# Softplus as one ScalarE function, and a quarter of the C-weighted sums handed from VectorE to ScalarE and GpSimd

## The chip, the core and the metric

The kernel runs on one core of a Trainium2 chip. The core has five engines with an instruction stream each: TensorE (PE; its weight loads are listed apart as PEld), VectorE (DVE), ScalarE (ACT), GpSimd (POOL) and SyncE (SP), which here issues the DMAs. They meet only through semaphores. SBUF is the working memory of 128 partitions; PSUM is the memory that TensorE writes, and GpSimd is given only SBUF tensors in this kernel.

The metric is the device time of one execution in microseconds (us). The kernel before takes 2202.61 us, the median of 3 runs (2201.52 to 2203.44).

## The reference, cut to what matters

The input is 8 rows of 512 positions with 256 features. For each row: a layer norm, a bidirectional selective state space layer, a layer norm added to the row, then a gated feed-forward layer with a layer norm added again. The part that the change touches is the state space layer:

```python
def step(h, inp):                                   # 512 positions, 512 channels d, 16 states n
    x_t, dt_t, B_t, C_t = inp
    dA = jnp.exp(dt_t[:, :, None] * A[None])
    h = dA * h + (dt_t * x_t)[:, :, None] * B_t[:, None, :]
    y = jnp.einsum('bdn,bn->bd', h, C_t) + D * x_t
    return (h, y)

def _branch(x_in, z, conv_w, conv_b, xp_w, dt_w, dt_b, A_log, Dp):
    xc = _causal_conv_silu(x_in, conv_w, conv_b)
    dt, Bm, Cm = jnp.split(xc @ xp_w.T, [DT_RANK, DT_RANK + D_STATE], axis=-1)
    dt = jax.nn.softplus(dt @ dt_w.T + dt_b)
    return _ssm_scan(xc, dt, -jnp.exp(A_log), Bm, Cm, Dp, z)

xz = u @ in_proj_w.T
x_in, z = jnp.split(xz, 2, axis=-1)
y_fwd = _branch(x_in, z, ...)                       # and y_bwd on the row reversed, with its own weights
return (y_fwd + y_bwd) @ out_proj_w.T
```

## The kernel before, in words

All arithmetic is float32. Of a row's work the recurrence is the largest part: 2 directions times 16 states make 32 **steps**, and each step has 4 **slots**, one for each of the 4 tiles of 128 channels, so that a row has 128 slots (SLOTS). A slot's work is spread over the engines:

- ScalarE computes decay = exp(a_neg * dt) for one channel tile and all positions, in a ring of 4 PSUM banks (L524).
- GpSimd computes drive = dtx * B for two slots at once, in a ring of 8 slots in SBUF (L490). B of the step is one row of DRAM, spread over the partitions by a DMA that SyncE issues, into the ring b_wide of 4 buffers (L408).
- VectorE runs the recurrence over the positions for two slots in one scan instruction, and so writes h (L754).
- TensorE transposes h of a finished step, one 128-position tile t in each slot, into one of two PSUM buffers h_t (L618).
- VectorE adds h_t times C of that tile (one number for each position) to acc (L778). There are 4 tiles t, so that each step has 4 such sums, one step late.

The rest of a row (projections, convolution, skip term, gate, feed-forward) is cut in **pieces** that are laid between the slots. TensorE fills one of two PSUM banks (banks), and ScalarE or VectorE empties it. The function place() gives each piece its slot: PAIR_WORK bounds what TensorE is given in two slots, DT_GAP is the least distance between two dt pieces, and LAGS says how many slots later each of the other engines takes its part. The tail of a row (gate, out_proj, feed-forward) lies in the first 76 slots of the next row, and the head of the next row (in_proj to dt_fwd) in the last 50 of this one. Each engine walks through unit(row, slot) and behind it the pieces of that slot, in this order and no other. walk() writes out row 0 and row 7, and rows 1 to 6 are three rounds of a loop whose body holds two rows.

Softplus is put together of parts: ScalarE makes relu(v), exp(-|v|), 1 + exp(-|v|) and its logarithm (L585 to L591), VectorE makes a correction for the rounding of the sum (L836), GpSimd adds and subtracts (L368, L375) and multiplies dt by xc (L380). The 4 tiles of dt_fwd of row 0, ahead of the first scan, are done on VectorE instead of GpSimd.

ScalarE has one set of function tables active at a time. Exp and Ln are in one set and Silu in another. use_table() loads a set (a table load, ACT_TABLE_LOAD) where the next function isn't in the active one; every slot begins with Exp, so that each piece with Silu costs a load ahead of it and one behind.

## Time and profile before

| what | value |
|---|---|
| median of 3 runs | 2202.61 us |
| the profiled execution's own time | 2200.45 us |
| span of its trace | 2198.7 us |
| VectorE busy | 2087.9 us, 95% |
| TensorE busy (matmuls) | 1644.4 us, 75% |
| GpSimd busy | 1425.1 us, 65% |
| ScalarE busy | 1238.7 us, 56% |
| granted TensorE clock, mean | 0.869 |
| bytes moved by DMA | 86.73 MB, 39 GB/s |

The span runs from the first to the last instruction of the program; the profiled execution's own time is 1.75 us longer. Busy is the time in which an engine has an instruction under way. A group row gives a line of the code, its engine, operation and tensors (written<-read), the number of instructions, then their busy time in us and the mean duration of one in ns, then the engine's idle time ahead of them and what ended it. The granted clock is a share of 2.4 GHz.

### The profile page before, as it was taken

The page shows a single profiled execution, that of the slowest core. Times are in us where ns is not written, and L with a number is a line of the kernel's source. Part 1 is how long each engine was busy: PE and PEld are TensorE (multiplying, and loading weights), DVE is VectorE, ACT ScalarE, POOL GpSimd, SP SyncE. Part 2 cuts the span into 40 slices and gives each one's busy share as a digit, 9 for nine tenths or more (in the row PEclk, how much of TensorE's full clock was granted, in tenths as well). Part 3 has the DMA queues.
Part 4 walks back from the last instruction along what each step waited for, and adds up shares of the span by engine and source line. Part 5 has one row for each costly group of instructions (what it writes and reads, how often), then busy time and mean ns, then how long its engine had stood idle before and what let it go on. Part 6 is the DMA issues. An engine that isn't in the chain of part 4 may idle for free. (4 is left out here: it accounts for less than half of the span.)

```text
span 2198.7 us, 26220 instructions
## 1 busy us (share of the span) xinstructions
PE 1644.4 (75%) x6976; PEld 1010.8 (46%) x6976; DVE 2087.9 (95%) x2239; ACT 1238.7 (56%) x1908; POOL 1425.1 (65%) x704
## 2 busy tenths in 40 slices
PE   7768667787777877778777887777877787777557
PEld 2344454444544445454444545445454454544444
DVE  4999999999999999999999999999999999999983
ACT  3656745647555574645756476473756648464321
POOL 0686965867757676576857667567775867658630
PEclk9879868989988999789988898989998989979558
DMA  3111111011111111011110111101111110101100
GB/s 115 48 34 36 34 54 34 29 45 35 54 29 39 39 41 49 24 34 44 47 41 25 49 32 44 43 25 48 35 49 34 30 48 30 49 24 39 43 15 10
DMA packets 55601, 86.73 MB, mean 39 GB/s; under 512 B 7954, under 2 KB 21522, under 8 KB 55444
## 3 DMA queue, kind: packets, MB, share of 16 engines
q1 hardware_dynamic: 55444, 84.92, 12.7%
q8 instruction: 64, 1.05, 0.2%
q14 instruction: 93, 0.76, 0.1%
HBM read 80.18 MB, written 4.72 MB: 39 GB/s over the span
## 5 line engine op out<-in xcount | busy, mean ns | idle before, releaser
L490 POOL TENSOR_TENSOR drive<-dtx,b_wide 128x1024 f32<-128x1024 f32 x512 | 1204.8, 2360 | 501.6 <-DVE h L754 438.6
L754 DVE TENSOR_TENSOR_SCAN h<-decay,drive 128x1024 f32<-128x1024 f32 x512 | 1166.4, 2278 | 4.7 <-DVE decay L744 0.9
L524 ACT ACTIVATE decay<-dt,a_neg 128x511 f32<-128x511 f32 x1024 | 662.8, 680 | 674.4 <-DVE h L754 668.1
L618 PE MATMUL h_t<-ident,h 128*128 128x128 f32 x4096 | 688.9, 307 | 420.0 <-DVE acc L778 399.8
L618 PEld LDWEIGHTS h_t<-ident,h 128*128 128x128 f32 x4096 | 514.7, 156 | 784.8 <-DVE acc L778 488.7
L778 DVE SCALAR_TENSOR_TENSOR acc<-h_t,c_nat,acc 128x512 f32<-128x512 f32 x1020 | 705.5, 732 | 8.6 <-PE h_t L618 8.3
L656 PE MATMUL banks<-wide,conv_diag 128*128 128x512 f32 x512 | 252.4, 613 | 9.2 <-ACT xc L561 6.5
L368 POOL TENSOR_TENSOR sp_log<-sp_log,sp_relu 128x512 f32<-128x512 f32 x60 | 76.3, 1272 | 113.4 <-ACT sp_log L591 113.4
L656 PEld LDWEIGHTS banks<-wide,conv_diag 128*128 128x128 f32 x512 | 92.2, 198 | 92.7 <-issue 76.3
L375 POOL TENSOR_TENSOR dt<-sp_log,sp_w 128x512 f32<-128x512 f32 x60 | 76.0, 1267 | 74.2 <-issue 39.1
L656 PE MATMUL banks<-normed_t,w_up 128*128 128x512 f32 x192 | 110.6, 699 | 14.4 <-ACT wide L604 13.2
L656 PE MATMUL banks<-normed_t,w_gate 128*128 128x512 f32 x192 | 104.9, 665 | 13.5 <-ACT sp_e L586 12.7
L656 PE MATMUL banks<-w_down,wide 128*128 128x256 f32 x384 | 104.6, 424 | 9.5 <-DVE wide L877 6.1
L510 ACT ACT_TABLE_LOAD x83 | 106.5, 1283 | 1.5
L836 DVE SCALAR_TENSOR_TENSOR sp_w<-sp_w,sp_e 128x512 f32<-128x512 f32 x64 | 67.0, 1047 | 25.9 <-ACT sp_w L590 25.9
L656 PEld LDWEIGHTS banks<-w_down,wide 128*128 128x128 f32 x384 | 78.9, 215 | 25.2 <-issue 13.9
L656 PE MATMUL banks<-proj,w_dt 97*128 97x512 f32 x128 | 80.1, 712 | 12.9 <-ACT wide L604 8.9
L656 PE MATMUL banks<-w_in,normed_t 128*128 128x512 f32 x128 | 80.8, 744 | 9.6 <-DVE x L865 6.6
L656 PE MATMUL banks<-normed_t,w_in 128*128 128x512 f32 x128 | 78.8, 743 | 5.0 <-DVE x L865 4.2
L380 POOL TENSOR_TENSOR dtx<-dt,xc 128x512 f32<-128x512 f32 x60 | 76.4, 1273 | 0.9
L656 PE MATMUL banks<-skip_diag,xc 128*128 128x128 f32 x512 | 66.5, 285 | 0.0
L585 ACT ACTIVATE sp_relu<-banks 128x512 f32<-128x512 f32 x64 | 37.6, 588 | 51.2 <-POOL dt L375 34.2
(82 smaller groups left out, 1229.0 us busy)
## 6 DMA issues: line engine op xcount, KB each, us to landing
b_wide<-b_rows SPq DMA_DIRECT2D x256, 256.0 KB, 3.2
x<-in_u SPq DMA_DIRECT2D x16, 512.0 KB, 4.8
out<-x SPq DMA_DIRECT2D x16, 256.0 KB, 2.3
w_in<-in_in_proj_w SPq DMA_DIRECT2D x1, 1024.0 KB, 6.0
acc<-in_w_gate SPq DMA_DIRECT2D x1, 768.0 KB, 6.2
acc<-in_w_up SPq DMA_DIRECT2D x1, 768.0 KB, 7.7
h<-in_w_down SPq DMA_DIRECT2D x1, 768.0 KB, 9.2
w_out<-in_out_proj_w SPq DMA_DIRECT2D x1, 512.0 KB
```

The lines of the kernel that those rows point to most:

```text
L368: eng.tensor_tensor(sp_log[:, :], sp_log[:, :], sp_relu[:, :], ALU.add).then_inc(softplus_summed, 1)
L375: eng.tensor_tensor(dt[:, r, arg, :], sp_log[:, :], sp_w[:, :], ALU.subtract).then_inc(dt_made, 1)
L380: eng.tensor_tensor(dtx[:, r, arg, :], dt[:, r, arg, :], xc[:, r, arg, :], ALU.mult).then_inc(dtx_made, 1)
L490: pool.tensor_tensor(drive[:, at:at + 2, :], dtx[:, r, j:j + 2, :], b_wide[:, step % RING, :].unsqueeze(1).broadcast_to([P, 2, L]), ALU.mu ...
L510: act.preload_act_table_set("natural_log_exp_and_others")
L524: act.activation(decay[:, slot % RING, lo:lo + L - 1], dt[:, r, j, lo:lo + L - 1], ACT.Exp, scale=a_neg[:, r, j, n:n + 1]).then_inc(decay_ ...
L585: act.activation(sp_relu[:, :], BANK(f), ACT.Relu)
L618: last = pe.transpose(h_t[:, number % 2, j * P:(j + 1) * P], h[:, step % 2, j, t * P:(t + 1) * P], ident[:, :])
L656: last = pe.matmul(into, *pairs[k], start=(k == 0), stop=(k == len(pairs) - 1))
L754: dve.tensor_tensor_scan(pair(h[:, step % 2], j), pair(decay, bank), pair(drive, slot % DRIVES), 0.0, ALU.mult, ALU.add).then_inc(scan_mad ...
L778: dve.scalar_tensor_tensor(out=summed, in0=h_t[:, number % 2, :], scalar=c, in1=summed, op0=ALU.mult, op1=ALU.add).then_inc(acc_made, 1)
L836: dve.scalar_tensor_tensor(out=sp_w[:, :], in0=sp_w[:, :], scalar=1.0, in1=sp_e[:, :], op0=ALU.subtract, op1=ALU.subtract).then_inc(correc ...
```

## The change

Four things change.

1. Softplus is one ScalarE function from a table set of its own. The five ScalarE instructions, the correction on VectorE and two of the three GpSimd instructions of each dt tile go; the product dtx stays on GpSimd, now for row 0's dt_fwd as well. The set has to be loaded ahead of each dt piece and the exponential set behind it.
2. Of the 4 sums of a step the one of tile t = 1 leaves VectorE. ScalarE scales h_t by C out of PSUM into h_scaled, a ring of 3 SBUF buffers (after the exponential of the step's last slot, for the step before), and GpSimd adds it to acc three steps late. TensorE waits for ScalarE's instead of VectorE's signal before it writes tile t = 3 over it. The gate waits for GpSimd's last sum ahead of tile 1, which it takes last.
3. The rows are written out instead of a loop over rows 1 to 6.
4. b_wide has 3 buffers instead of 4, DT_GAP is 0 instead of 3, and GpSimd takes its pieces 8 slots late.

```diff
-DT_GAP = 3
+DT_GAP = 0
+B_RING = 3
+ON_POOL = 1
+SCALED = 3
+POOL_LAG = 3
+ON_DVE = tuple(t for t in range(T) if t != ON_POOL)
...
-    with eng.Fori(0, (BATCH - 2) // 2) as i:
-        iteration(Row(1, i, 2), LATER, True)
-        iteration(Row(2, i, 2), LATER, True)
+    for number in range(1, BATCH - 1):
+        iteration(Row(number), LATER, True)
...
+        def h_t_free(eng, row, step, t):
+            if t == ON_POOL:
+                eng.wait_ge(h_scaled_made, row.count(STEPS, step + 1))
             else:
+                eng.wait_ge(acc_made, row.count(SUMS, sums(step, t)))
...
(GpSimd, at the end of a slot pair)
+                if j == 0 and step >= POOL_LAG:
+                    accumulate(row, step - POOL_LAG)
+                elif j == 0 and not row.first():
+                    accumulate(row + -1, STEPS + step - POOL_LAG)
+            def accumulate(row, step):
+                pool.wait_ge(h_scaled_made, row.count(STEPS, step + 1))
...
+                pool.tensor_tensor(summed, summed, h_scaled[:, (STEPS * row.index() + step) % SCALED, :], ALU.add).then_inc(pool_acc_made, 1)
...
(ScalarE, at the end of a slot)
+                if j == ON_POOL + 2 and step:
+                    scale_h_t(row, step - 1)
+                elif j == ON_POOL + 2 and not row.first():
+                    scale_h_t(row + -1, STEPS - 1)
+            def scale_h_t(row, step):
...
+                act.wait_ge(h_t_made, row.count(SLOTS, J * step + ON_POOL + 1))
+                wait(act, pool_acc_made, row.count(STEPS, step + 1 - SCALED))
+                act.activation(h_scaled[:, (STEPS * row.index() + step) % SCALED, :], h_t[:, ON_POOL % 2, :], ACT.Copy,
+                               scale=c_nat[:, row.parity, r, ON_POOL, n:n + 1]).then_inc(h_scaled_made, 1)
...
(ScalarE, a dt piece)
-                    use_table("exp")
+                    use_table("softplus")
...
-                    act.activation(sp_relu[:, :], BANK(f), ACT.Relu)
-                    act.activation(sp_e[:, :], BANK(f), ACT.Abs).then_inc(done, 1)
-                    act.wait_ge(done, f.emptied())
-                    act.activation(sp_e[:, :], sp_e[:, :], ACT.Exp, scale=-1.0).then_inc(exp_made, 1)
-                    act.wait_ge(exp_made, made)
-                    act.activation(sp_w[:, :], sp_e[:, :], ACT.Copy, bias=1.0).then_inc(one_plus_made, 1)
-                    act.activation(sp_log[:, :], sp_e[:, :], ACT.Ln, bias=1.0).then_inc(log_made, 1)
+                    act.activation(dt[:, r, arg, :], BANK(f), ACT.Softplus).then_inc(done, 1)
...
(VectorE)
                 step, t = divmod(slot - J, J)
+                if t == ON_POOL:
+                    return
...
-                    for t in range(T):
+                    for t in (*ON_DVE, ON_POOL):
+                        if t == ON_POOL:
+                            dve.wait_ge(pool_acc_made, row.count(STEPS, STEPS))
```

How the instructions stand, on three engines. First VectorE in one plain step of a loop row, before:

```order
L740 REGISTER_ALU
L754 SCALAR_TENSOR_TENSOR h<-decay,drive 128x1024
L769 REGISTER_ALU
L778 SCALAR_TENSOR_TENSOR acc<-h_t,c_nat,acc 128x512 x2
L740 REGISTER_ALU
```

and after (the scan is L791 now, the sum L815):

```order
L791 SCALAR_TENSOR_TENSOR h<-decay,drive 128x1024
L815 SCALAR_TENSOR_TENSOR acc<-h_t,c_nat,acc 128x512
L791 SCALAR_TENSOR_TENSOR h<-decay,drive 128x1024
L815 SCALAR_TENSOR_TENSOR acc<-h_t,c_nat,acc 128x512 x2
L791 SCALAR_TENSOR_TENSOR h<-decay,drive 128x1024
```

Behind every second scan stands one sum instead of two, and the register instructions of the loop's waits are gone.

Then ScalarE at slots 113 to 118 of a loop row, where the dt tiles of the next row's forward direction are made; before, one tile:

```order
L524 ACTIVATE decay<-dt,a_neg 128x511 x2
L529 REGISTER_ALU
L585 ACTIVATE sp_relu<-banks 128x512
L586 ACTIVATE sp_e<-banks 128x512
L587 REGISTER_ALU
L588 ACTIVATE sp_e<-sp_e 128x512
L589 REGISTER_ALU
L590 ACTIVATE sp_w<-sp_e 128x512
L591 ACTIVATE sp_log<-sp_e 128x512
L233 REGISTER_ALU
L524 ACTIVATE decay<-dt,a_neg 128x511 x2
```

and after, two tiles at once and the next convolution tile (decay is L546 now, h_scaled L560, the table load of exponential or softplus L532, the one of Silu L600):

```order
L546 ACTIVATE decay<-dt,a_neg 128x511 x4
L560 ACTIVATE h_scaled<-h_t,c_nat 128x512
L532 ACT_TABLE_LOAD
L623 ACTIVATE dt<-banks 128x512 x2
L532 ACT_TABLE_LOAD
L546 ACTIVATE decay<-dt,a_neg 128x511 x2
L600 ACT_TABLE_LOAD
L600 ACTIVATE xc<-banks,b_conv 128x512
L532 ACT_TABLE_LOAD
L546 ACTIVATE decay<-dt,a_neg 128x511 x2
L560 ACTIVATE h_scaled<-h_t,c_nat 128x512
```

Five instructions of a dt tile became one, with a table load on either side, and a scaled copy of h_t stands behind every fourth exponential. In the whole program ScalarE executes 267 table loads instead of 167 (L503, L510, L561, L597 and L604 of the kernel before), in 128 excursions from the exponential set.

Last GpSimd at the dt_bwd pieces of a later row, before:

```order
L367 REGISTER_ALU
L368 TENSOR_TENSOR sp_log<-sp_log,sp_relu 128x512
L233 REGISTER_ALU
L490 TENSOR_TENSOR drive<-dtx,b_wide 128x1024
L233 REGISTER_ALU
L375 TENSOR_TENSOR dt<-sp_log,sp_w 128x512
L233 REGISTER_ALU
L490 TENSOR_TENSOR drive<-dtx,b_wide 128x1024
L380 TENSOR_TENSOR dtx<-dt,xc 128x512
```

and after (drive is L486 now, the sum L505, dtx L517):

```order
L505 TENSOR_TENSOR acc<-acc,h_scaled 128x512
L517 TENSOR_TENSOR dtx<-dt,xc 128x512
L486 TENSOR_TENSOR drive<-dtx,b_wide 128x1024 x2
L505 TENSOR_TENSOR acc<-acc,h_scaled 128x512
L517 TENSOR_TENSOR dtx<-dt,xc 128x512
```

Two instructions of each dt tile left, and one sum came between every two drives.

## Rows read from the trace of the kernel before

**Rows 1.** The page's head: span, then each engine's busy time, share, instructions.

```profile
span 2198.7 us, 26220 instructions
PE 1644.4 (75%) x6976; PEld 1010.8 (46%) x6976; DVE 2087.9 (95%) x2239; ACT 1238.7 (56%) x1908; POOL 1425.1 (65%) x704
```

**Rows 2.** Waits of VectorE: total us, times, longest us.

```profile
DVE sp_w L836 <- ACT sp_w L590: 25.9, 4, 20.7
...
DVE acc L778 <- PE h_t L618: 8.3, 18, 1.0
```

**Rows 3.** Timeline of VectorE, plain step: start us, us, engine, line, operation.

```profile
1012.09 2.28 DVE L754 TENSOR_TENSOR_SCAN h<-decay,drive 128x1024 f32<-128x1024 f32 x1
1014.28 1.38 DVE L778 SCALAR_TENSOR_TENSOR acc<-h_t,c_nat,acc 128x512 f32<-128x512 f32 x2
1015.58 2.28 DVE L754 TENSOR_TENSOR_SCAN h<-decay,drive 128x1024 f32<-128x1024 f32 x1
```

**Rows 4.** Costliest groups: drive, decay, GpSimd's sum, VectorE's correction.

```profile
L490 POOL TENSOR_TENSOR drive<-dtx,b_wide 128x1024 f32<-128x1024 f32 x512 | 1204.8, 2360 | 501.6 <-DVE h L754 438.6
...
L524 ACT ACTIVATE decay<-dt,a_neg 128x511 f32<-128x511 f32 x1024 | 662.8, 680 | 674.4 <-DVE h L754 668.1
...
L368 POOL TENSOR_TENSOR sp_log<-sp_log,sp_relu 128x512 f32<-128x512 f32 x60 | 76.3, 1272 | 113.4 <-ACT sp_log L591 113.4
...
L836 DVE SCALAR_TENSOR_TENSOR sp_w<-sp_w,sp_e 128x512 f32<-128x512 f32 x64 | 67.0, 1047 | 25.9 <-ACT sp_w L590 25.9
```

**Rows 5.** The same view: table load, Silu with a bias operand, Relu.

```profile
L510 ACT ACT_TABLE_LOAD x83 | 106.5, 1283 | 1.5
...
L561 ACT ACTIVATE xc<-banks,b_conv 128x512 f32<-128x512 f32 x64 | 42.3, 685 | 11.6 <-PE banks L656 11.0
...
L585 ACT ACTIVATE sp_relu<-banks 128x512 f32<-128x512 f32 x64 | 37.6, 588 | 51.2 <-POOL dt L375 34.2 <-PE banks L656 11.8 <-DVE dt L375 5.2
```

**Rows 6.** Stretches: length, busy of PE, PEld, DVE, ACT, POOL; clock, DMA, GB/s.

```profile
998.09:1040.07 41.98, 35.72 (x148) 18.34 (x147) 41.98 (x38) 24.75 (x36) 27.25 (x12) 1.00 0.12 38
1040.07:1080.51 40.44, 31.48 (x134) 17.68 (x133) 40.04 (x35) 35.76 (x52) 33.35 (x19) 0.92 0.09 28
...
974.35:981.35 7.00, 6.77 (x26) 5.74 (x27) 7.00 (x8) 2.49 (x4) 3.44 (x2) 0.69 0.32 112
991.04:998.09 7.05, 6.82 (x17) 3.47 (x18) 7.05 (x7) 3.13 (x5) 3.49 (x2) 0.67 0.37 112
```

**Rows 7.** Timeline of ScalarE around a table load.

```profile
603.33 1.28 ACT L510 ACT_TABLE_LOAD   x1
...
604.62 1.30 ACT L524 ACTIVATE decay<-dt,a_neg 128x511 f32<-128x511 f32 x2
```

**Rows 8.** Tile acc, gate product: duration in ns min/median/max.

```profile
L845 DVE TENSOR_TENSOR acc<-acc,z x32: 677/679/2532, 308.8 to 2135.0; 128x512 f32<-128x512 f32 x32
```

**Rows 9.** Timeline of VectorE at a turn of the loop.

```profile
825.36 0.06 DVE L744 MEMSET decay<- 128x2 f32 x1 [2.60 <-ACT decay L524]
```

**Rows 10.** Timeline of the start: first projection, a dt product, the first scan.

```profile
39.31 0.59 ACT L566 ACTIVATE proj<-banks 96x512 f32<-96x512 f32 x1 [3.78 <-PE banks L656]
...
42.44 1.10 PE L656 MATMUL banks<-proj,w_dt 97*128 97x512 f32 x2 [1.03 <-ACT sp_e L586]
...
60.67 2.29 DVE L754 TENSOR_TENSOR_SCAN h<-decay,drive 128x1024 f32<-128x1024 f32 x1
```

**Rows 11.** Timeline of TensorE: transposes and convolution at either clock.

```profile
1039.93 1.04 PE L618 MATMUL h_t<-ident,h 128*128 128x128 f32 x8
...
1044.19 1.88 PE L656 MATMUL banks<-wide,conv_diag 128*128 128x512 f32 x4
...
1057.71 1.97 PE L618 MATMUL h_t<-ident,h 128*128 128x128 f32 x8 [2.12 <-DVE acc L778]
...
1061.18 3.28 PE L656 MATMUL banks<-wide,conv_diag 128*128 128x512 f32 x4
```

**Rows 12.** DMA issues: instructions, KB each, median us to landing.

```profile
b_wide<-b_rows SPq DMA_DIRECT2D x256, 256.0 KB, 3.2
```

More of the change, by code:

```diff
@@ L77 @@
     "act": {"": (4, {"conv_bwd": 2, "norm_x1": 2, "x_t": 2, "conv_fwd": 2, "z": 2})},
-    "dve": {"stats": (0, {}), "": (2, {"gate": 0, "up_proj": 0, "dt_fwd": 4, "dt_bwd": 4})},
-    "pool": {"sum": (6, {}), "dt": (8, {}), "": (10, {})},
+    "dve": {"stats": (0, {}), "": (2, {"gate": 0, "up_proj": 0})},
+    "pool": {"": (8, {})},
 }
@@ L163 @@
 ENDING = in_order([x for x in LATER_ORDER if x[2] == TAIL])
+FIRST_SKIP = next(slot for slot, name, arg, _, _ in FIRST["dve"] if (name, arg) == ("d_term", ON_POOL)) // J - 1
 def fill_numbers():
@@ L431, in unit @@
                     load_b(row, 1)
-                    load_b(row, 2)
-                if j == 0 and step + 3 < STEPS:
-                    load_b(row, step + 3)
+                if j == 0 and step + 2 < STEPS:
+                    load_b(row, step + 2)
             def piece(row, name, arg, part):
@@ L438, in piece @@
                     emptied(sp, row, ("x_proj", arg))
-                    for k in range(RING):
-                        wait(sp, b_wide_loaded[k], row.count(16 * STEPS // RING, 16 if arg else -16 * STEPS // RING))
                     sp.dma_start(b_rows[row.parity, arg], proj[DT_RANK:DT_RANK + N_STATE, arg, :]).then_inc(b_stored[arg], 16)
@@ L507, in use_table @@
             def use_table(which):
-                if which == "exp" and table[0] != "exp":
-                    act.preload_act_table_set("natural_log_exp_and_others")
+                if which != table[0] and which in TABLES:
+                    act.preload_act_table_set(TABLES[which])
                 table[0] = which
@@ L517, in unit @@
                 if n == 0:
-                    act.wait_ge(dt_made, row.count(2 * J, J * r + j + 1))
+                    emptied(act, row, ("dt_bwd" if r else "dt_fwd", j))
                 if slot == 0 and row.i is None and row.number == 0:
@@ L604, in piece @@
                     act.activation(hidden[:, arg, :], BANK(f), ACT.Silu, scale=SCALE).then_inc(done, 1)
-            walk(act, "act", unit, piece, lambda row: None)
+            walk(act, "act", unit, piece, drain)
         @block.tensor
@@ L614, in transpose_step @@
                 pe.wait_ge(scan_made, row.count(SLOTS, J * step + J))
-                wait(pe, acc_made, row.count(SLOTS, number + 1 - 2))
+                if t >= 2:
+                    h_t_free(pe, row, step, t - 2)
+                elif step:
+                    h_t_free(pe, row, step - 1, t + 2)
+                elif not row.first():
+                    h_t_free(pe, row + -1, STEPS - 1, t + 2)
                 for j in range(J):
@@ L790, in drain @@
             def drain(row):
-                for number in range(SLOTS - J, SLOTS):
-                    accumulate(row, *divmod(number, J))
+                for t in ON_DVE:
+                    accumulate(row, STEPS - 1, t)
             def moments(kind, count, src, tiles):
```

101 lines of the change are left out of this document (53 added, 48 removed).

## The prediction

> **What bounds the kernel now.** I read the page's head first: VectorE is busy for 2087.9 of 2198.7 us, 95%, the next engine 75% [rows 1]. Then the waits of VectorE: the largest single wait in the rows, 20.7 us, lies ahead of the first scan, and 1020 sums waited 8.3 us in all for TensorE [rows 2]. So between 60.7 us and the end of row 7 VectorE's own line is the time. Its timeline shows the beat: scan at 1012.09, two sums at 1014.28, next scan at 1015.58, so 3.49 us for two slots and 7.0 for a step, of which two sums take 1.30, 0.65 each [rows 3]. GpSimd's drives and ScalarE's decays wait for the scans (438.6 and 668.1 us [rows 4]): they have slack. Last the stretches, since a mean hides them [rows 6]. In the plain steps 998 to 1040 the clock is 1.00, TensorE is busy 85% and ScalarE 59%. In 1040 to 1080, five steps that hold dt_fwd and conv_bwd of the next row, ScalarE is busy for 35.76 of 40.44 us. And in two single steps TensorE, at 0.69 and 0.67 of its clock, is busy for 6.77 of 7.00 and 6.82 of 7.05.
>
> All sums below are against the profiled execution: 2198.7 us of span and 1.75 outside it, 2200.45; the median of the runs is 2.2 higher.
>
> **What goes from VectorE.** 8 rows of 32 steps lose one sum each: 256 x 0.65 = 166 us. The correction L836 took 67.0 us in 64 instructions, 1047 ns each [rows 4], though the same shape costs 0.68 at the median elsewhere [rows 8]; 4 of them lie in the start, counted below, and the other 60 give 62 us. The loop turns twice, and at a turn VectorE waited 2.60 us for the first decay [rows 9]; written out, nothing turns: 5 us, if code arrives in time, which the old rows 0 and 7, already written out, suggest; if not, 0. The register instructions that vanish stood in an engine without gaps: nothing.
>
> The start: TensorE's dt products wait for the projection, done at 39.9, and the first scan stood at 60.67 [rows 10]. Now: a load 1.28 and a read of 0.59 [rows 5], then three times a product of 1.10 [rows 10] with a read behind it, some at once: the last dt at about 45.7. GpSimd's last dtx takes 1.27 and the first drive 2.36 [rows 4]: 49.4. Saved: 11 us.
>
> Floor, if VectorE stays the only bound: 2198.7 - 166 - 62 - 5 - 11 = 1955 us. A plain step is then 6.35 us.
>
> **What comes to ScalarE.** A scaled copy isn't in the trace; Relu out of PSUM takes 588 ns, an instruction of that size with an operand per partition 685 [rows 5]. These are its bounds, and I take 0.68, as scale is such an operand. Softplus: no row; between 0.59 and 0.69, and the input is PSUM, so 0.6. In all 256 x 0.68 = 174 and 64 x 0.6 = 38 come, 64 x 2.9 (five instructions of 0.59 to 0.63, overlapping) = 186 go, and 100 more table loads at 1.283 [rows 5] are 128: 1239 + 154 = 1393 us. That is under 70% of any time I forecast, but it isn't even. In the five steps from 1040.07: 35.76 - 4 x 2.9 + 4 x 0.6 + 5 more loads (6.4) + 5 copies (3.4) = 36.4 us, against 5 x 6.35 = 31.8 that VectorE needs there. The ring of 4 decays lets ScalarE run ahead by about one pair of slots, which it also has to win back. So 5 us a row beyond the floor, in 7 rows: 35 us.
>
> The new wait: the copy stands behind every fourth decay and waits for TensorE's transpose of tile 1, whose buffer VectorE frees 1.3 us after a scan ends; with transposes at 0.5 each and a product still under way, the copy ends 2.7 to 3.4 us after that scan. Queued behind it are the piece of that slot and the next two decays (1.3), due 7.65 us after the same scan. A convolution pair (load, two Silu, load: 3.9) makes them 0.3 to 1.1 late, two such a row; before, the same piece could start as soon as the decays were done. A lone dt piece (3.2) just fits. With the odd dt_bwd or gate_proj beside it I take 2 us a row, 14 us.
>
> A page bears on the loads. The trace has a load at 603.33 that takes 1.28 and the next exponential at 604.62, with 1.5 us idle ahead of 83 loads in all [rows 5, 7]. The Trainium skill, "ScalarE: Activation LUTs", section "What ACT_TABLE_LOAD costs", adds a drain of about 1380 ns to each switch, 2.66 us in total. By that, as an estimate, the 13 loads of the five steps would add 18 us a row, and the kernel would end near 2150. The row shows none of it, so I price a load at 1.283.
>
> **What comes to GpSimd.** 256 sums of the shape of L368, 1.27 each [rows 4]: 325 us; two of three dt instructions go (152), 4 come: 1603 us in all. A plain step is two drives (2.33 apart) and a sum, 5.95 us against VectorE's 6.35, so GpSimd stays ahead, with a lead of 3 pairs of slots less one drive, some 7 us. Four dtx in the five tight steps cost 5.1 and gain back 2: hidden. Its sum waits for h_scaled of three steps ago, released at about the same scan that releases the drive in front of it; behind that wait stand only drives due three pairs later. Bounds for the sum: 1.27 from below, and 2.36, the drive with twice the elements, from above; I take 1.27, same shape and same operands.
>
> VectorE's instructions with both inputs in SBUF are sometimes held up: the gate product takes 679 ns at the median and 2532 at most [rows 8]; the scans, with one input in PSUM, take 2.28 beside a drive each time [rows 3]. GpSimd goes from 65% busy to about 79%, so I add 5 us for the gate, the norms and the waits of the last sum; the bounds are 0 and a whole drive of 2.36 ahead of each of the 32 gate products, 75 us less the 11 that their mean holds already, 64. On this the Trainium skill, "SBUF — State Buffer", section "SBUF: two separate sides", says that such an instruction and a GpSimd one exclude each other for the whole instruction; by its rule alone, as an estimate, the worst case is the same 64 us. The rows' maximum agrees with it, their median says that it is rare.
>
> b_wide with 3 buffers: a load starts when the drive three steps back is done and lands in 3.2 us [rows 12], two steps (12 us) before its use. Nothing, and if SyncE is held at a store for 8 us, still nothing.
>
> **What comes to TensorE.** No work is added. At full clock 8 transposes take 1.04 us and 4 convolution products 1.88; at the low level 1.97 and 3.28 [rows 11]. In the two steps at 0.69 and 0.67 TensorE has 0.2 us to spare, so the 0.65 can't be had there, nor in about one more a row [rows 6]: 3 x 0.6 x 7 = 12 us. Tile 3's transpose now waits for ScalarE's copy; TensorE has a piece and tile 2 in between, so only a late ScalarE shows there, which is counted.
>
> **Sum.** 1955 + 35 + 14 + 5 + 12 = 2021 us of span, 2023 with what lies outside; I forecast 2022 us.
>
> **The rivals.**
> - *VectorE stays the bound everywhere.* For it: VectorE idles in only 0.4 us of the five steps although ScalarE is 88% busy [rows 6]. Against: 36.4 us of ScalarE don't fit in 31.8. Time: 1955 + 5 + 2 = 1962.
> - *GpSimd becomes the bound.* If its sum takes nearer 2.36 than 1.27, a plain step is 2 x 2.33 + 2.33 = 7.0 us, as now. About 20 steps a row are plain enough to lose the 0.65: 104 us on 1955, and the five ScalarE steps mostly hide in it. Time: about 2065. Against: three GpSimd instructions of just this shape are at 1.27.
> - *ScalarE's copy puts half the excursions on the path.* Were TensorE late by one piece of 1.7 us when the copy is due, each of the 128 excursions would be exposed by 1 us: 1955 + 128 + 7 = 2090.
> - *The same, in full: slower than before.* The copy is queued in ScalarE, TensorE's tile 3 behind it, VectorE's sum behind that, and the next decays behind the copy. If this ring leaves no lead at all, an excursion (3.2 us of load, function, load) stands on the path whole, less what VectorE does meanwhile. From 1.9 us each, (2202 - 1960) / 128, the kernel is slower; at 2.0 it takes 2218. For it: the low clock doubles transposes and products, and the copy then ends 4.5 us after the scan. Against: the clock is 1.00 in most plain steps, and there are 4 us between the copy's end and the deadline.
>
> **How the numbers follow.** Forecast 0.62 (1985 to 2055 by its own terms), VectorE alone 0.15, GpSimd 0.12, half exposed 0.07, fully exposed 0.04. The range reaches from the first rival to the half exposed one: 1955 to 2090. What a measurement of this kernel can tell is about 0.2%, 4 us. Every case but the last is faster by far more: faster 0.96, same 0.01, slower 0.03.
>
> **What would show it.** VectorE's beat should alternate between 2.85 and 3.5 us, and its busy time fall to about 1850. Right on ScalarE: its busy share in the five steps reaches 90% or more, and VectorE's waits name the decay or h_t there; the row is longest over its floor in those steps. If decay waits are few, the first rival holds. If VectorE waits for the drive in plain steps, GpSimd bounds. A table load should again be followed at once, and the first scan should start near 50 us. The forecast is wrong if Softplus or GpSimd's sum takes much longer than its neighbour of the same shape, or if written-out code brings gaps at places where no semaphore is late.

## The result and the profile after

The changed kernel takes 2105.5 us (median of 4 runs, 2103.55 to 2108.12), the kernel before beside it 2203.03 us: a ratio of 0.9559, 95% interval 0.9545 to 0.9574. It is faster, by 97.5 us, but the forecast was 2022 us with a range up to 2090. Of the gain that was forecast 83.5 us did not come.

The head of the page (span; then for each engine busy time, share of the span and instructions), to be laid beside [rows 1]:

```profile
span 2104.2 us, 23553 instructions
...
PE 1584.2 (75%) x6976; PEld 1006.6 (48%) x6976; DVE 1867.8 (89%) x1907; ACT 1388.8 (66%) x2008; POOL 1591.1 (76%) x844
```

VectorE's busy time fell by 220 us, to 1868, where about 1850 was expected. Yet its share fell from 95% to 89%: it stands idle for 236 us instead of 111. ScalarE (1393 forecast, 1389 found) and GpSimd (1603 forecast, 1591 found) are as busy as was worked out. So only a small part of the miss is in what the instructions take. Most of it is in who waits for whom.

The costliest groups (busy us, mean ns | idle us ahead of them), to be laid beside [rows 4, 5]:

```profile
L791 DVE TENSOR_TENSOR_SCAN h<-decay,drive 128x1024 f32<-128x1024 f32 x512 | 1166.6, 2279 | 60.2 <-issue 55.4
...
L815 DVE SCALAR_TENSOR_TENSOR acc<-h_t,c_nat,acc 128x512 f32<-128x512 f32 x765 | 538.4, 730 | 55.4 <-PE h_t L655 53.4
L505 POOL TENSOR_TENSOR acc<-acc,h_scaled 128x512 f32<-128x512 f32 x255 | 324.5, 1272 | 16.5 <-ACT h_scaled L560 16.5
L560 ACT ACTIVATE h_scaled<-h_t,c_nat 128x512 f32<-128x512 f32 x256 | 174.6, 682 | 220.2 <-PE h_t L655 202.3
...
L532 ACT ACT_TABLE_LOAD x183 | 234.8, 1283 | 3.2
...
L911 DVE SCALAR_TENSOR_TENSOR wide<-banks,wide 128x512 f32<-128x512 f32 x48 | 32.9, 685 | 58.2 <-PE banks L693 57.6
```

The new copy takes 682 ns, GpSimd's sum 1272 and a load 1283, each as priced. New is what stands behind the bars: three groups of VectorE with some 55 us of idle time each, where the sum had 8.3 in [rows 2], and 202 us in which ScalarE stands at the copy and waits for TensorE.

The waits of VectorE (us in total, times, longest us), beside [rows 2]:

```profile
DVE wide L911 <- PE banks L693: 57.6, 18, 11.1
DVE h L791 <- issue: 55.4, 38, 2.9
DVE acc L815 <- PE h_t L655: 53.4, 37, 4.3
DVE decay L781 <- ACT decay L546: 25.0, 1, 25.0
```

The last row is the start. Of the others, "issue" ahead of the scan is a late ScalarE: the decays came late there, and no semaphore is named. The other two name TensorE, which the forecast had counted as covered. Of the first row's 57.6 us, 23.1 lie behind the last scan and were there before (23.0); 30.1 lie in step 9, in rows 1 to 7.

Where the idle time lies can be added up by step over all eight rows, from the starts of VectorE's scans and its busy time between them (us; e1 is the kernel before with its rows written out, so its column is the right one to compare with):

| steps of a row | before | e1 | after |
|---|---|---|---|
| 2, 3 (out_proj) | 1.1 | 1.0 | 16.1 |
| 8 | 2.1 | 2.1 | 6.9 |
| 9 (up_proj, gate_proj) | 3.8 | 1.8 | 31.8 |
| 10 to 14 | 7.7 | 7.8 | 11.3 |
| 22 to 25 (conv_fwd) | 0.0 | 0.0 | 11.4 |
| 26 to 31 (dt_fwd, conv_bwd of the next row) | 8.6 | 3.5 | 64.8 |
| all 32 | 31.8 | 23.1 | 153.6 |

The stretch of five steps that [rows 6] had at 40.44 us (steps 26 to 30 of row 3), and below it step 17 of the same row, which had 0.69 of the clock (length, busy of PE, PEld, DVE, ACT, POOL; clock, DMA share, GB/s):

```profile
985.90:1029.68 43.78, 33.11 (x139) 19.39 (x138) 32.26 (x27) 36.54 (x46) 34.80 (x20) 0.88 0.13 40
...
924.84:931.52 6.68, 6.45 (x26) 5.48 (x27) 6.44 (x6) 3.25 (x5) 4.23 (x3) 0.71 0.39 118
```

The forecast gave ScalarE 36.4 us of work in the five steps. It has 36.5. But the stretch is 43.8 us long instead of 37: VectorE idles for 11.5 us of it, and ScalarE itself for 7.2. An engine that idles a sixth of a stretch doesn't bound it by its work alone. Something makes it wait too.

**The ring, read in one place.** All engines in step 28 of row 3 (start us, us, engine, line, operation, and in brackets the idle time ahead and what ended it):

```profile
1001.32 1.91 PE L693 MATMUL banks<-proj,w_dt 97*128 97x512 f32 x2
...
1004.46 0.69 ACT L560 ACTIVATE h_scaled<-h_t,c_nat 128x512 f32<-128x512 f32 x1 [2.08 <-PE h_t L655]
...
1005.16 1.28 ACT L532 ACT_TABLE_LOAD   x1
1006.46 1.09 ACT L623 ACTIVATE dt<-banks 128x512 f32<-128x512 f32 x2
...
1007.10 3.68 PE L693 MATMUL banks<-wide,conv_diag 128*128 128x512 f32 x4 [2.69 <-ACT dt L623]
...
1010.62 1.04 PE L655 MATMUL h_t<-ident,h 128*128 128x128 f32 x8
...
1011.26 1.41 DVE L815 SCALAR_TENSOR_TENSOR acc<-h_t,c_nat,acc 128x512 f32<-128x512 f32 x2 [4.29 <-PE h_t L655]
```

Read it downwards. The products of two dt pieces are done at 1003.2, and both banks are full. But the copy stands ahead of them in ScalarE's program, and waits 2.08 us for a transpose. Then come the copy, the load and the two pieces. Only now, at 1007.1, is a bank empty again. TensorE has waited 2.69 us for it with the convolution, and the next transposes of h are queued behind the convolution. VectorE's sum waits for these: 4.29 us. Each engine waits for work that is stuck behind another wait. And the convolution, after TensorE's 2.69 us of idle time, takes 3.68 us at the low clock, where [rows 11] has 1.88 at the full one.

The low clock is a large part of what this ring costs. Step 28 of row 2 holds the same work. TensorE waits for the bank there too (2.94 us), but VectorE idles for 1.04 us in the step, and not for 4.78. The two stretches, row 2 above (length, busy of PE, PEld, DVE, ACT, POOL; clock, DMA share, GB/s; in row 3 six of TensorE's instructions more fall into the longer step):

```profile
749.22:756.71 7.49, 4.52 (x20) 2.68 (x20) 6.45 (x6) 6.69 (x9) 5.68 (x4) 1.00 0.00 0
1001.24:1012.59 11.35, 8.66 (x26) 4.55 (x25) 6.57 (x6) 6.77 (x9) 7.38 (x5) 0.74 0.00 1
```

Rows 1 to 6 have pieces in this step. Row 2 alone has a clock of 1.00. The other five have 0.66 or 0.74 and 3.35 to 4.81 us of idle time. With row 2's 1.04 in all six, the step's 22.1 us over the run would be 6, as an estimate from these rows.

Step 9 of the same row has the same ring, and there what is stuck at its end is VectorE's reading of a bank:

```profile
857.43 0.69 ACT L560 ACTIVATE h_scaled<-h_t,c_nat 128x512 f32<-128x512 f32 x1 [3.54 <-PE h_t L655]
858.14 1.28 ACT L636 ACT_TABLE_LOAD   x1
...
859.43 1.09 ACT L636 ACTIVATE wide<-banks 128x512 f32<-128x512 f32 x2
...
860.08 3.52 PE L693 MATMUL banks<-normed_t,w_up 128*128 128x512 f32 x4 [2.69 <-ACT wide L636]
...
863.64 0.69 DVE L911 SCALAR_TENSOR_TENSOR wide<-banks,wide 128x512 f32<-128x512 f32 x1 [4.18 <-PE banks L693]
```

ScalarE waited 3.54 us at the copy, with gate pieces behind it. TensorE waited 2.69 for the bank, and VectorE 4.18 for what TensorE put in it. The clock has its part here as well: in e10, a run below with the same order of pieces, step 9 idles for 4.2 to 4.3 us in the three rows (1 to 3) where its clock is 0.86, and for 2.6 in the four (4 to 7) where it is 1.00.

**And late decays, read in another.** ScalarE and VectorE in steps 26 and 27:

```profile
987.50 0.69 ACT L560 ACTIVATE h_scaled<-h_t,c_nat 128x512 f32<-128x512 f32 x1 [1.49 <-PE h_t L655]
988.21 1.28 ACT L532 ACT_TABLE_LOAD   x1
989.50 0.60 ACT L623 ACTIVATE dt<-banks 128x512 f32<-128x512 f32 x1
990.12 1.28 ACT L600 ACT_TABLE_LOAD   x1
991.41 0.69 ACT L600 ACTIVATE xc<-banks,b_conv 128x512 f32<-128x512 f32 x1
992.12 1.28 ACT L532 ACT_TABLE_LOAD   x1
993.41 2.52 ACT L546 ACTIVATE decay<-dt,a_neg 128x511 f32<-128x511 f32 x4
...
994.80 2.29 DVE L791 TENSOR_TENSOR_SCAN h<-decay,drive 128x1024 f32<-128x1024 f32 x1 [2.48 <-issue]
```

This is what the forecast had priced: copy, three loads and two pieces take 5.9 us, and the two decays behind them are late for the scan of step 27. The decays are late in steps 27, 29 and 31, 40.8 us over the whole run. The late sums of step 28 are another 22.1. Of the rest of the row only 23 and 25 have late decays to speak of, 9.6 us; the largest entries there are TensorE's, in steps 9, 2, 8 and 14.

### The profile page after: what moved, and what is told of

It reads as the page before. It is cut to its first block and busy times, and to the rows that moved or that the text cites. A ratio compares the mean times of both kernels' runs of the same rounds, so it can differ in the third digit from the quotient of the medians.

```text
span 2104.2 us, 23553 instructions
## 1 busy us (share of the span) xinstructions
PE 1584.2 (75%) x6976; PEld 1006.6 (48%) x6976; DVE 1867.8 (89%) x1907; ACT 1388.8 (66%) x2008; POOL 1591.1 (76%) x844
## 5 line engine op out<-in xcount | busy, mean ns | idle before, releaser
L486 POOL TENSOR_TENSOR drive<-dtx,b_wide 128x1024 f32<-128x1024 f32 x512 | 1206.2, 2360 | 280.7 <-DVE h L791 280.2
L791 DVE TENSOR_TENSOR_SCAN h<-decay,drive 128x1024 f32<-128x1024 f32 x512 | 1166.6, 2279 | 60.2 <-issue 55.4
L655 PE MATMUL h_t<-ident,h 128*128 128x128 f32 x4096 | 641.2, 302 | 321.3 <-DVE acc L815 295.2
L546 ACT ACTIVATE decay<-dt,a_neg 128x511 f32<-128x511 f32 x1024 | 661.4, 681 | 311.3 <-DVE h L791 308.2
L815 DVE SCALAR_TENSOR_TENSOR acc<-h_t,c_nat,acc 128x512 f32<-128x512 f32 x765 | 538.4, 730 | 55.4 <-PE h_t L655 53.4
L505 POOL TENSOR_TENSOR acc<-acc,h_scaled 128x512 f32<-128x512 f32 x255 | 324.5, 1272 | 16.5 <-ACT h_scaled L560 16.5
L560 ACT ACTIVATE h_scaled<-h_t,c_nat 128x512 f32<-128x512 f32 x256 | 174.6, 682 | 220.2 <-PE h_t L655 202.3
L532 ACT ACT_TABLE_LOAD x183 | 234.8, 1283 | 3.2
L517 POOL TENSOR_TENSOR dtx<-dt,xc 128x512 f32<-128x512 f32 x64 | 80.8, 1269 | 146.2 <-ACT dt L623 146.2
L693 PE MATMUL banks<-normed_t,w_up 128*128 128x512 f32 x192 | 119.3, 744 | 40.9 <-ACT wide L636 27.7
L693 PE MATMUL banks<-normed_t,w_gate 128*128 128x512 f32 x192 | 97.8, 624 | 15.1 <-ACT normed_t L590 10.3
L911 DVE SCALAR_TENSOR_TENSOR wide<-banks,wide 128x512 f32<-128x512 f32 x48 | 32.9, 685 | 58.2 <-PE banks L693 57.6
L693 PE MATMUL banks<-w_in,normed_t 128*128 128x512 f32 x128 | 75.1, 685 | 6.3 <-DVE x L899 3.9
L693 PEld LDWEIGHTS banks<-normed_t,w_up 128*128 128x128 f32 x192 | 39.1, 226 | 80.8 <-ACT wide L636 33.2
L693 PEld LDWEIGHTS banks<-skip_diag,xc 128*128 128x128 f32 x512 | 68.0, 214 | 12.6 <-ACT xc L600 10.4
```

The costliest lines, as they stand in the source:

```text
L486: pool.tensor_tensor(drive[:, at:at + 2, :], dtx[:, r, j:j + 2, :], b_wide[:, step % B_RING, :].unsqueeze(1).broadcast_to([P, 2, L]), ALU. ...
L505: pool.tensor_tensor(summed, summed, h_scaled[:, (STEPS * row.index() + step) % SCALED, :], ALU.add).then_inc(pool_acc_made, 1)
L517: pool.tensor_tensor(dtx[:, r, arg, :], dt[:, r, arg, :], xc[:, r, arg, :], ALU.mult).then_inc(dtx_made, 1)
L532: act.preload_act_table_set(TABLES[which])
L546: act.activation(decay[:, slot % RING, lo:lo + L - 1], dt[:, r, j, lo:lo + L - 1], ACT.Exp, scale=a_neg[:, r, j, n:n + 1]).then_inc(decay_ ...
L560: act.activation(h_scaled[:, (STEPS * row.index() + step) % SCALED, :], h_t[:, ON_POOL % 2, :], ACT.Copy, scale=c_nat[:, row.parity, r, ON ...
```

## The experiments

The theory after the comparison (A): the copy's wait, placed ahead of the pieces, keeps the two banks full, and so stops TensorE and in the end VectorE. The rivals: (B) ScalarE has too much work in steps 26 to 31, loads above all; (C) both, in different steps; (D) GpSimd's port and queue. Each run is compared with runs of the kernel before on the same chip (2200 to 2204 us); intervals are 95%.

### e1: the rows written out, nothing else

```diff
-    with eng.Fori(0, (BATCH - 2) // 2) as i:
-        iteration(Row(1, i, 2), LATER, True)
-        iteration(Row(2, i, 2), LATER, True)
+    for number in range(1, BATCH - 1):
+        iteration(Row(number), LATER, True)
```

> The kernel before with rows 1 to 6 written out and nothing else. Both theories: the two turns of the loop cost VectorE 2.6 us each, so 2203 - 5 = 2198 us. If written-out code brings stalls of its own, the time stays at 2203 or rises.

Measured: 2193.57 us (2192.99 to 2194.8), ratio 0.9957 (0.994 to 0.9974). Twice the 5 us that the turns of the loop were given. VectorE's idle time fell by 8.7 us. 5.1 of them lie in steps 26 to 31 and are the waits at the two turns (step 31 of rows 2 and 4), and 2.0 lie in step 9. So the loop cost more than the waits at its turns.

### e2: Softplus and written rows, all four sums on VectorE

```diff
-ON_POOL = 1
+ON_POOL = 99
```

(and no copy and no GpSimd sum; the rest of the change stays, b_wide with 3 buffers, DT_GAP 0 and the new lags too)

> The changed kernel with all four sums of a step back on VectorE; softplus as one function, rows written out, b_wide of 3 and the new lags stay. Theory A (ScalarE's copy waits for TensorE ahead of the pieces, and that is where the gain went): without the copy the pieces run early, so the saving of the start, the loop and the corrections comes nearly whole: 2203 - 11 - 5 - 62 = 2125, up to 2135. Theory B (the 100 additional table loads are what makes ScalarE's pieces late): the waits stay, 2155 to 2175.

Measured: 2146.9 us (2145.11 to 2149.23), ratio 0.9744 (0.9728 to 0.976), between the two expectations. VectorE's idle time is 45.8 us in all, 24.9 of it in steps 26 to 31. Its waits, by name:

```profile
DVE h L786 <- issue: 18.6, 17, 2.5
...
DVE acc L810 <- PE h_t L650: 13.6, 20, 1.7
```

So Softplus with its 100 loads, together with item 4 of the change, brings some 21 us of stalls into steps 26 to 31 (24.9 against e1's 3.5) without any copy. With the copy it is 61, and the other steps, which had hardly more in e2 than in e1, get theirs from it. No run separates item 4, above all the dt pieces standing closer together (DT_GAP 0), from the loads here. Softplus without the moved sum is worth 47 us against e1, the moved sum only 41 of its 166.

### e3: the copy behind the pieces

The same copy, waiting for the same transpose, but taken up ahead of the next step's first decay, when ScalarE has emptied the banks of that step.

```diff
+                if j == 0 and step >= 2:
+                    scale_h_t(row, step - 2)
+                elif j == 0 and not row.first():
+                    scale_h_t(row + -1, STEPS + step - 2)
...
-                if j == ON_POOL + 2 and step:
-                    scale_h_t(row, step - 1)
```

> The changed kernel with ScalarE's scaled copy of h_t moved from behind the fourth exponential of a step, ahead of that slot's pieces, to behind them, ahead of the first exponential of the next step. Same instructions. Theory A: the pieces empty their banks 2 to 3 us earlier, TensorE and behind it VectorE's sums wait less; of the 165 us that VectorE is idle now, 60 to 90 go: 2015 to 2045. Theory B: the order of copy and piece hardly matters, since the loads are the same: 2090 to 2110.

Measured: 2097.32 us (2095.74 to 2098.35), ratio 0.9518 (0.9503 to 0.9534). Only 8 us better than the change. But the table by step says why, and it isn't a small effect:

| idle of VectorE, 8 rows, us | after | e3 |
|---|---|---|
| steps 2, 3 | 16.1 | 1.3 |
| step 8 | 6.9 | 0.1 |
| step 9 | 31.8 | 8.4 |
| steps 22 to 25 | 11.4 | 9.0 |
| steps 26 to 31 | 64.8 | 97.6 |

In steps 2, 3, 8 and 9 the ring is gone: 55 us of idle time became 10 (e1 has 5), and the granted clock of steps 8 and 9 is 1.00 in all rows. There theory A is shown: the place of the copy causes the stalls, with the low clock that comes with them. In steps 26 to 31 the later copy does harm instead, and two causes are possible: the loads, or something else in the order.

### e4: Relu for Softplus, no loads for it

```diff
-                    use_table("softplus")
+                    use_table("exp")
...
-                    act.activation(dt[:, r, arg, :], BANK(f), ACT.Softplus).then_inc(done, 1)
+                    act.activation(dt[:, r, arg, :], BANK(f), ACT.Relu).then_inc(done, 1)
```

> The changed kernel with Relu in the place of Softplus, so that the dt pieces need no table load (the output is another one): 100 loads fewer, same number of functions. Theory A: the waits at the gate, out_proj and convolution pieces stay; only those at dt pieces shrink: 2065 to 2085. Theory B: most of the idle time goes, 2000 to 2030.

The kernel leaves Softplus out, so its output is another one. Measured: 2068.5 us (2065.93 to 2070.86), ratio 0.9384 (0.9368 to 0.9399). The 100 loads are 128 us of ScalarE's time, and 37 us of the kernel's. Steps 26 to 31 go from 64.8 to 33.8 us of idle time; of the late decays 25.3 of 40.8 us stay, of step 28's late sums 6.5 of 22.1. Steps 2, 3, 8 and 9 keep 55.4, as in the kernel after (54.8): the loads of Softplus aren't what is wrong there. Step 28 also runs at a higher clock here (0.78 or 1.00), so that not all of its 16 us need be the loads'.

### e5: the edits of e3 and e4 at once

> The changed kernel with both edits: the scaled copy behind the pieces (as e3) and Relu for Softplus, no loads for dt pieces (as e4; the output is another one). Theory A (the copy's wait ahead of the pieces) and theory B (the loads) each took back a part only: e3 won steps 2, 8, 9, 22 and 24 and lost 6 us a row in steps 26 to 31, e4 won 5 us a row in steps 26 to 31. Theory C: they are one thing, ScalarE's queue around the copy; in steps 26 to 31 the copy stands late behind two or three loads, elsewhere the piece stands late behind the copy's wait. Then both edits leave nothing but light stalls: 1985 to 2010. If the two costs merely add: 2098 - 37 = 2061. If TensorE were the limit in those steps: above 2050.

Measured: 2096.9 us (2096.15 to 2097.77), ratio 0.9514 (0.9498 to 0.9529). Theory C's 1985 to 2010 fell. With no Softplus load left the late copy costs what it cost with them: 91.3 us of idle time in steps 26 to 31 (97.6 in e3). So the loads of Softplus aren't why e3 stalls there. The time is also above the 2050 that was named for TensorE as the limit, but TensorE isn't short of time: it is busy for 31.96 of the 45.31 us of the five steps of row 3, and waits. TensorE, ScalarE and VectorE in step 27 of row 3 of e5:

```profile
994.78 1.04 PE L656 MATMUL h_t<-ident,h 128*128 128x128 f32 x8
...
995.65 1.88 PE L694 MATMUL banks<-wide,conv_diag 128*128 128x512 f32 x4
...
997.62 1.28 ACT L601 ACT_TABLE_LOAD   x1 [4.13 <-PE banks L694]
...
998.91 0.69 ACT L601 ACTIVATE xc<-banks,b_conv 128x512 f32<-128x512 f32 x1
999.62 1.28 ACT L532 ACT_TABLE_LOAD   x1
1000.91 0.69 ACT L560 ACTIVATE h_scaled<-h_t,c_nat 128x512 f32<-128x512 f32 x1
...
1001.75 1.09 PE L656 MATMUL h_t<-ident,h 128*128 128x128 f32 x4 [3.77 <-ACT h_scaled L560]
...
1002.88 0.75 DVE L816 SCALAR_TENSOR_TENSOR acc<-h_t,c_nat,acc 128x512 f32<-128x512 f32 x1 [3.87 <-PE h_t L656]
```

Now the queue runs the other way round. ScalarE waits 4.13 us for the convolution piece. The copy is behind it, though its tile was transposed by 995.8. Tile 3's transpose needs the buffer that the copy frees: TensorE waits 3.77, VectorE 3.87. The load here is Silu's, which the change doesn't touch. Two places of this one copy, and each is wrong where the other is right: ahead of the piece it is better when the piece's product is the later of the two (here), behind it when the transpose is (steps 2, 3, 8 and 9). This reading rests on the order in the traces.

### e6: late in steps 0 to 24, early in 25 to 31

```diff
+EARLY = range(25, STEPS)
...
+                if j == 0 and step >= 2 and step - 1 not in EARLY:
+                    scale_h_t(row, step - 2)
...
+                if j == ON_POOL + 2 and step in EARLY:
+                    scale_h_t(row, step - 1)
```

> The changed kernel with the copy behind the pieces in steps 0 to 24 and ahead of them, as in the change, in steps 25 to 31. Theory C: the stalls of steps 2 (2.0 us a row), 8 and 9 (5) and 22 and 24 (1) go as in e3, those of steps 26 to 31 stay as they are: 2105 - 50 = 2055, between 2048 and 2062. A theory in which e3's gain and loss are one shift of the same wait from one place to another: about 2097.

Measured: 2061.5 us (2058.2 to 2067.79), ratio 0.9347 (0.9331 to 0.9362): as expected from adding e3's gain in the early steps to the change's behaviour in the late ones. Nothing but the place of one instruction differs from the change, and it is worth 44 us. The four runs lie 10 us apart, and the two near 2058 have a mean granted clock of 0.903, the two near 2066 one of 0.893. In the profile of the slowest four of the six rows 1 to 6 have a clock of 1.00 in step 28 and idle for 1.04 us there, as row 2 of the change does.

### e7: e6 with the dt_fwd and conv_bwd pieces in pairs

Two pieces with the same function stand together, so that one load serves both: 232 loads instead of 267.

```diff
-    + several("dt_fwd", NEXT, [0]) + several("conv_bwd", NEXT, [0, 1]) + several("dt_fwd", NEXT, [1, 2])
-    + several("conv_bwd", NEXT, [2]) + several("dt_fwd", NEXT, [3]) + several("conv_bwd", NEXT, [3])
+    + several("dt_fwd", NEXT, [0, 1]) + several("conv_bwd", NEXT, [0, 1]) + several("dt_fwd", NEXT, [2, 3])
+    + several("conv_bwd", NEXT, [2, 3])
...
+PAIRED |= {("conv_bwd", j, NEXT): ("conv_bwd", j + 1, NEXT) for j in range(0, J, 2)}
+PAIRED |= {("dt_fwd", j, NEXT): ("dt_fwd", j + 1, NEXT) for j in range(0, J, 2)}
```

> e6 and, in steps 26 to 31, the pieces in pairs of one function: dt_fwd 0 and 1, conv_bwd 0 and 1, dt_fwd 2 and 3, conv_bwd 2 and 3, so that 8 table loads do there instead of 13. Theory C: ScalarE's need in those steps falls by 6.4 us a row, below VectorE's: e6 - 30, so 2015 to 2035. If the two-bank ring bounds instead (a pair holds both banks longer): no gain or a loss, 2055 or more.

Measured: 2023.39 us (2020.88 to 2023.47), ratio 0.9175 (0.916 to 0.919). 38 us for 35 loads less, 45 us of ScalarE's time. But the pairs also change which piece holds a bank when, and from profile to profile only some 20 us of VectorE's idle time go in steps 26 to 31, where the loads were; 8 go in steps 22 to 25. So what a load costs can't be read from the 38.

### e8: the pairs alone, the copy where the change has it

> The changed kernel with the pieces of steps 26 to 31 in pairs as in e7, the copy where the change has it. Theory C: the stalls of steps 26 to 31 shrink, those of steps 2, 8, 9, 22 and 24 stay: 2105 - 30 = 2065 to 2085. If the banks bound: 2105 or more.

Measured: 2077.62 us (2075.37 to 2079.75), ratio 0.9428 (0.9412 to 0.9444). 28 us better than the change, and 54 us behind e7. Step 28, which had 22.1 us of idle time in the change, has none, and step 26, at whose end VectorE waits for the decays of step 27, has 21.0 instead of 14.9. The pairs alone are worth 28, the place of the copy alone 44, both together 82. Neither contains the other. That the two give 10 us more together than their sum isn't firm, since e6's own runs lie 10 us apart. The Trainium skill, "ScalarE: Activation LUTs", section "Table sets: the hidden batching unit", says to batch activations by table set; e7 and e8 agree. A load has no fixed price in the kernel's time: 37 us for 100 loads less in e4, 28 (e8) and 38 (e7) for 35 less with the pieces in another order.

### e9: ScalarE takes up x_proj and dt_fwd two slots earlier

In e7 step 26 was still 10.66 us long, and TensorE waited 2.78 us there for the bank of a dt piece.

```diff
-    "act": {"": (4, {"conv_bwd": 2, "norm_x1": 2, "x_t": 2, "conv_fwd": 2, "z": 2})},
+    "act": {"": (4, {"conv_bwd": 2, "norm_x1": 2, "x_t": 2, "conv_fwd": 2, "z": 2, "x_proj": 2, "dt_fwd": 2})},
```

> The kernel of e7 with ScalarE's pieces of the x_proj and dt_fwd units started two steps behind TensorE instead of four. In e7 step 26 still leaves VectorE about 4.2 us a row without work, and there TensorE waits 2.78 us for a bank that ScalarE's Softplus of dt_fwd empties. If that stall is TensorE waiting for a piece that ScalarE takes up only steps later, some 3 us of the 4.2 go, in about 7 row passes: 2003 us (1995 to 2012). If the wait is set by ScalarE's load itself, the time stays at 2023. If the earlier pieces hold up the decays of their own steps instead, it rises above 2027.

(The unit of this lag is the slot; the expectation says steps where it should say slots.)

Measured: 2009.3 us (2007.96 to 2009.72), ratio 0.9126 (0.9111 to 0.9142): within the first theory's 1995 to 2012, 6 us above its middle. Step 26 takes 7.57 us on the average of rows 1 to 6. The five steps of row 3, and the head of the page:

```profile
946.55:981.84 35.29, 29.41 (x138) 16.78 (x137) 31.95 (x26) 30.05 (x42) 34.70 (x20) 1.00 0.18 57
...
PE 1538.4 (77%) x6976; PEld 980.1 (49%) x6976; DVE 1866.5 (93%) x1907; ACT 1341.8 (67%) x1973; POOL 1591.9 (79%) x844
```

43.78 us in the change, 35.29 here, for the same VectorE work (32.26 and 31.95). The granted clock of the stretch is 1.00 instead of 0.88. TensorE has the same instructions, in another order and with shorter waits; which of the two gave it the clock isn't separated. GpSimd is busy for 34.70 of 35.29 us, so that it has hardly any slack left in these five steps. This is the fastest kernel of the study, 96 us ahead of the change.

### e10: GpSimd's sum on one column

```diff
-                pool.tensor_tensor(summed, summed, h_scaled[:, (STEPS * row.index() + step) % SCALED, :], ALU.add).then_inc(pool_acc_made, 1)
+                pool.tensor_tensor(summed[:, 0:1], summed[:, 0:1], h_scaled[:, (STEPS * row.index() + step) % SCALED, 0:1], ALU.add).then_inc(pool_acc_made, 1)
```

> The changed kernel with GpSimd's addition made on a single column, so that the sum of tile 1 is left out except for one column; the output is another one. This takes nearly all of GpSimd's new work away (255 times 1.27 us) and leaves the copy, its wait and its place alone. If GpSimd bounds nothing and the copy's wait is what stops the chain, only VectorE's four normalizations of step 11, held up to 935 ns each beside GpSimd, get shorter: 32 times 0.3 to 0.46 us, and the time is 2085 to 2100. If GpSimd's queue were what holds up the steps, the time would be 2065 or below. With no effect of GpSimd on VectorE at all it would be 2105.

The kernel leaves out all but one column of the sum. Measured: 2103.75 us (2099.43 to 2105.02), ratio 0.9551 (0.9535 to 0.9567), which is the change's own ratio within the interval. Two of its groups:

```profile
L505 POOL TENSOR_TENSOR acc<-acc,h_scaled 128x1 f32<-128x1 f32 x255 | 49.0, 192 | 22.9 <-ACT h_scaled L560 22.9
...
L849 DVE TENSOR_SCALAR x<-x,mean_var_in,rstd_in 128x256 f32<-128x256 f32 x32 | 22.3, 757 | 0.6 <-ACT rstd_in L577 0.6
```

Without 275 us of GpSimd's work the kernel takes the same time: GpSimd's new sum bounds nothing in the change. The time is above the 2085 to 2100 that was expected. VectorE's busy time between the first and the last scan did fall, by 8 us, 6 of them in the normalizations of step 11. Its idle time rose by 7 (step 8 from 6.9 to 20.0, while step 9 fell from 31.8 to 24.2). Both follow the clock: step 8 of rows 4 to 7 has 0.58 here and 4.02 us of idle time in each, that of rows 2 and 3 has 1.00 and 0.39.

## Why the prediction was wrong, point by point

The direction held, the time didn't. The time lies outside the stated range, 15.5 us above its upper end. In spans the forecast was 2021 and the profile shows 2104.2:

- **The views and the bound: right in the plain steps.** VectorE's step of two slot pairs takes 6.34 us in the plain steps (6.35 forecast), and 16 of the 32 steps of a row (1, 3 to 7, 13, 15 to 21, 23 and 25) became shorter by 0.61 to 0.89 us on the mean of rows 1 to 6.
- **The start: right.** The first scan starts at 50.17 (49.4 forecast, 60.67 before).
- **The durations of the new instructions: right.** Copy 0.682 (0.68), Softplus 0.597 (0.6), GpSimd's sum 1.272 (1.27), a load 1.283 and the next function right behind it (1005.16 to 1006.46). The drain that the Trainium skill, "ScalarE: Activation LUTs", section "What ACT_TABLE_LOAD costs", adds to each switch isn't in the row. The 2150 us that its rule would have given is nearer to the result than the forecast was, 45 us above it, but by luck: its mechanism isn't what the time went to.
- **The busy time of VectorE: 15 us too low.** Between the first and the last scan it fell by 208 us; 228 (166 + 62) less 5 was forecast. In e2, where only the correction had gone, it fell by 59. The 5 us for instructions held up beside GpSimd were put on the gate product, which got no slower (1036 ns before, 989 after). It was the normalization of x that did, from 469 to 935 ns on the mean of 32, 15 us in all. Of the 20 us between 228 and 208 the two make 13, the correction 3 (59 for 62), and some 4 have no group.
- **The loop: 4 us too little.** e1 took 8.7 us of idle time away, not 5.
- **The low clock of TensorE: 12 us that weren't there.** The two steps of [rows 6] at 0.69 and 0.67, steps 17 and 19 of row 3, were to keep their 7.0 us. Step 17 took 6.68, with the clock at 0.71 and TensorE busy for 6.45 where it had 6.77. Step 19 had the clock at 1.00 and took 6.33. "Busy for 6.77 of 7.00" was read as work that can't shrink; it could. What the low clock did cost lay elsewhere, in the ring of the next point.
- **ScalarE and its new wait: 35 + 14 us forecast; this step failed.** VectorE's idle time went from 23.1 us (e1) to 153.6: 130 us, where this and the low clock were given 61. 61 us of it lie in steps 26 to 31, and 65 in the other steps of the table. The prediction had the queue behind the copy in view (the piece of that slot and two decays) but measured it against one deadline alone, the decays' 7.65 us after the scan. The late decays of the tight steps came near in size, 40.8 us in steps 27, 29 and 31 where 35 was forecast, but in part by luck. The 35 came from work that doesn't fit, 36.4 us in 31.8, and ScalarE idled for 7.2 us there. In e4, with 30.1 us of work by the same sum (36.5 less 6.4), 25.3 us of late decays stay. So it is the queue behind the copy more than the sum of the work. The second chain it left out. The piece behind the copy holds one of two banks, TensorE's next product waits for the bank, the transposes wait behind the product, and VectorE behind them: 22 us in step 28, and elsewhere the 45 that e3 takes away in steps 2, 3, 8 and 9 of the 65, where 14 was forecast. Nor did it ask what this chain costs at TensorE's low clock: 3.35 to 4.81 us in step 28 where 1.04 is the price at the full one. It wrote down a wait of TensorE's for ScalarE for tile 3 only, and set it to nothing since a late ScalarE was "counted".

The sum over: 15 of busy time, -4 of the loop, 0.5 of the start, 69 of idle time (130 less 61) and 2.4 of a longer tail behind the last scan make 83, as found (2104.2 less 2021). The longer tail isn't the change's own: e1 has 73.6 us behind the last scan as well, e3 70.6.

The result lies between the last two rivals. The one that "puts half the excursions on the path" (2090 us, given 0.07) is nearest in size, and a TensorE that is late when the copy is due is what the traces show. The chain from the copy over TensorE to VectorE stands in the last one (2218 us, given 0.04), but by way of tile 3's buffer; the two banks are in neither. And both pictures were too even: not 128 excursions by 1 us each. Between the first and the last scan VectorE has 61 gaps of over 0.5 us with 131.7 us in them, and 32 of over 2 us make 98.7 of that. "VectorE stays the bound everywhere" was argued against by ScalarE's throughput, 36.4 us in 31.8; e9 shows the five steps at 35.3, ScalarE busy for 30.1, but with 5 loads fewer, so it doesn't answer that argument. "GpSimd becomes the bound" is ruled out for the change by e10.

What is shown: that the place of the copy is worth 44 us in e6 and 54 with the pairs; that the pairs in steps 26 to 31, with their 35 loads less, are worth 28 to 38; that Softplus's 100 loads are worth 37 (e4); that GpSimd's sum bounds nothing. Read from rows with the same work at two clocks, and not from a run of its own: that the ring is dearer at the low clock (3.35 to 4.81 us against 1.04 in step 28). What is only argued: that what VectorE idles in e9 beyond e1 (61 us, of which e1 has 23) goes back to the same ring. What stays open: what brings the low clock in some rows and not in others, what item 4 of the change does by itself, why written-out rows save more than the waits at the turns, and where the few us of VectorE's busy time are.

## What to carry to other kernels

An instruction that waits, put ahead of one that would be ready, costs what is stuck behind the ready one, and not its own duration. Before placing it, list for each thing queued behind it the buffer that it holds and who waits for that buffer; with two banks the answer is a chain of three engines. And where a stretch is longer than its busiest engine's work, as here with 36.5 us of ScalarE in 43.8, look for the ring before counting work. Where the same step takes different times in different rows, lay their granted clocks beside each other: a chain through TensorE is dearer at the low one.

## What the hardware showed that wasn't expected

The normalization of x on VectorE (128x256, float32, input and output in SBUF) has a minimum of 399 ns and a median of 408, but 935 on the mean, as some stand beside GpSimd. Four of them in step 11 of row 3 (GpSimd and VectorE):

```profile
878.83 2.36 POOL L486 TENSOR_TENSOR drive<-dtx,b_wide 128x1024 f32<-128x1024 f32 x1 [0.93 <-DVE h L791]
879.22 4.04 DVE L849 TENSOR_SCALAR x<-x,mean_var_in,rstd_in 128x256 f32<-128x256 f32 x4
...
881.14 1.32 POOL L505 TENSOR_TENSOR acc<-acc,h_scaled 128x512 f32<-128x512 f32 x1
```

They take 4.04 us where four minima are 1.6. One by one they take 2126, 1349, 401 and 400 ns. When the first began, 1.97 us of the drive were left, and it ended 0.15 us behind the drive; the second ended 0.15 us behind GpSimd's sum. In e10, with the sum shortened to 0.19 us, the mean is 757 ns. This agrees with the Trainium skill, "SBUF — State Buffer", section "SBUF: two separate sides", where a VectorE instruction that uses the ports shared with GpSimd and a GpSimd instruction exclude each other for the whole of the one that began first; the scans and the sums out of PSUM, which stood beside GpSimd all the time, kept their 2.28 and 0.73.

TensorE's granted clock changes with the work unchanged: the same 6976 matmuls were busy for 1644 us before, 1584 in the change and 1538 in e9, at a mean granted clock of 0.869, 0.881 and 0.904. It doesn't simply follow VectorE's stalls: between the scans VectorE idled for 31.8 us before and for 153.6 in the change.
